# Moving the layer norm's weight and offset for chunks 2 to 7 from VectorE to ScalarE

**Profiler page.** The page is one execution under the profiler, slowest core; times in us unless marked ns, Lnnn a source line. Parts: engine busy times, 40 slices in busy tenths (PEclk is TensorE's granted clock), DMA queues, the critical chain, the costliest instruction groups (busy, mean ns, idle before and its releaser), DMA issues.

```text
span 331.2 us, 11913 instructions
## 1 busy us (share of the span) xinstructions
PE 280.2 (85%) x4969; PEld 238.5 (72%) x4969; DVE 231.1 (70%) x531; ACT 157.0 (47%) x309; POOL 136.6 (41%) x259
## 2 busy tenths in 40 slices
PE   3799999999999876846699998999999988887910
PEld 2477777888777665635568887888889988886910
DVE  4779888999998886893686759965456666654410
ACT  3368777777787675555642262221234433332200
POOL 6345554455454541400241101101137058787564
PEclk9999999999999997979799999999999999997985
DMA  6911111111111179311240101110103123333222
GB/s 202 286 31 45 41 36 36 36 37 36 36 38 40 30 239 352 98 34 34 66 126 13 34 0 32 34 32 3 32 12 85 40 58 48 40 43 39 26 24 24
DMA packets 23844, 20.65 MB, mean 62 GB/s; under 512 B 2208, under 2 KB 19872, under 8 KB 23792
## 3 DMA queue, kind: packets, MB, share of 16 engines
q1 hardware_dynamic: 20096, 17.14, 17.0%
q0 software_dynamic: 3696, 2.76, 6.3%
HBM read 14.25 MB, written 5.64 MB: 60 GB/s over the span
## 4 chain that ended last, share of the span: by engine, by line
PE 65%; DVE 13%; issue 8%; POOL 7%; DMA 2%; ACT 2%; POOLq 1%; SPq 0%; DVEq 0%
PE turned_probs L553 9%; PE turned_probs L682 8%; PE bank L568 6%; PE scores L663 5%; POOL out_rows L502 5%; PE scores L665 5%; PE scores L664 5%; PE scores L545 5%; PE bank L640 4%; PE scores L539 4%; PE bank L523 3%; POOL xe L486 2%; PE bank L584 2%; PE bank L519 2%; PE bank L520 2%
## 5 line engine op out<-in xcount | busy, mean ns | idle before, releaser
L839 ACT ACTIVATE silu<-scores 128x512 f32<-128x512 f32 (+1 forms) x60 | 32.4, 540 | 94.7 <-PE scores L665 92.4
L1149 DVE TENSOR_TENSOR gated<-silu,scores 128x512 f32<-128x512 f32 (+1 forms) x60 | 36.9, 615 | 36.6 <-ACT silu L839 33.6
L453 POOL TENSOR_TENSOR k_masked<-qk,slot_mask 128x512 f32<-128x512 f32 x32 | 33.4, 1042 | 61.3 <-issue 34.2
L663 PE MATMUL scores<-unit_parts,w_high 128*128 128x512 f32 (+1 forms) x120 | 49.3, 411 | 4.0 <-DVE unit_parts L1000 2.9
L758 ACT ACTIVATE probs_t<-turned_probs 128x1024 f32<-128x1024 f32 x32 | 32.8, 1024 | 35.5 <-PE turned_probs L553 35.5
L927 DVE TENSOR_REDUCE row_max<-scores 128x16 f32<-128x1024 f32 x32 | 39.2, 1224 | 14.1 <-PE scores L545 13.4
L682 PEld LDWEIGHTS turned_probs<-w_sb,gated 128*128 128x128 f32 x352 | 45.9, 193 | 4.0 <-DVE gated L1149 2.0
L682 PE MATMUL turned_probs<-w_sb,gated 128*128 128x128 f32 x352 | 47.0, 277 | 0.5 <-DVE gated L1149 0.4
L665 PE MATMUL scores<-unit_parts,w_low 128*128 128x512 f32 (+1 forms) x120 | 44.2, 368 | 0.0
L664 PE MATMUL scores<-unit_parts,w_high 128*128 128x512 f32 (+1 forms) x120 | 44.1, 367 | 0.0
L933 DVE TENSOR_TENSOR shifted<-scores,row_max 128x1024 f32<-128x1024 f32 x32 | 39.2, 1224 | 1.1
(11 more groups left out here) (172 smaller groups left out, 480.9 us busy)
## 6 DMA issues: line engine op xcount, KB each, us to landing
xc_t<-in_turned SPq DMA_DIRECT2D x32, 128.0 KB, 2.1
w_sb<-in_w SPq DMA_DIRECT2D x2, 1792.0 KB, 12.1
normed<-t_sb SPq DMA_DIRECT2D x8, 256.0 KB, 2.3
out_rows<-x_sb SPq DMA_DIRECT2D x8, 256.0 KB, 2.3
x_sb<-in_x SPq DMA_DIRECT2D x2, 256.0 KB, 3.7
x_sb<-in_x SPq DMA_DIRECT2D x1, 512.0 KB, 5.6
xe<-normed,from_row POOLq DMA_INDIRECT x21, 2.6
out_rows<-ye,to_row POOLq DMA_INDIRECT x21, 3.3
```

The costliest lines, as they stand in the source:

```text
L453: pool.tensor_tensor(k_masked[:, par, :, :], qk[:, par, 1, :].unsqueeze(1).to_broadcast([P, J, P]), slot_mask[:, :].unsqueeze(2).to_broadc ...
L663: pe.matmul(into, w_high[:, m % 2, k, columns], high, start=True, stop=False)
L1149: dve.tensor_tensor(gated[:, n % 2, f, 0:width], silu[:, f % 2, 0:width], bank[2 * (f % 2) + 1][:, 0:width], ALU.mult).then_inc(gated_read ...
```

**Starting point.**

- median of 3 runs: 336.22 us (335.13 to 339.11)
- the profiled execution: 333.27 us, span 331.2 us
- TensorE matmul busy: 280.2 us (85%)
- VectorE busy: 231.1 us (70%)
- ScalarE busy: 157.0 us (47%)
- GpSimd busy: 136.6 us (41%)
- mean granted TensorE clock: 0.964

**Task.**

```python
def _layernorm(x, axis=-1, eps=1e-05):
    m = jnp.mean(x, axis=axis, keepdims=True)
    v = jnp.var(x, axis=axis, keepdims=True)
    return (x - m) / jnp.sqrt(v + eps)

# x: (64, 64, 128); xattn: 16 heads of 8, scale 8 ** -0.5
x = x + xattn(_layernorm(x), ctx, ctx, mask, Wq, Wk, Wv, Wo)

def ffn(x, ln_g, ln_b, Wr, W1, W3, W2, W1s, W3s, W2s):   # x: 4096 tokens of 128
    h = (x - mu) * rsqrt(var + eps) * ln_g + ln_b
    logits = h @ Wr                                      # 7 routed experts
    top_vals, top_idx = top_k(logits, 2)
    gates = softmax(top_vals)
    # each expert takes the first CAPACITY (366) choices of it
    ye = (silu(xe @ W1) * (xe @ W3)) @ W2                # F = 512
    routed = scatter_add(ye * gate)
    shared = silu(h @ W1s) * (h @ W3s) @ W2s
    return routed + shared

x = x + ffn(_layernorm(x), ...)
```

**Modification.** ScalarE, in an activation with a scale and a bias per partition, now reads the PSUM bank of chunks 2 to 7 and writes `h_t`; VectorE did this with one operation that multiplies and adds. VectorE still scales chunks 0 and 1. ScalarE scales chunks 2 and 3 behind the silu of slot 0 and ahead of the normalising of chunk 4, chunk 4 behind the silu of slot 1 and ahead of the rounded copy of chunk 1, chunks 5 and 6 behind the silus of slots 2 and 3, and chunk 7 behind that of slot 4. Each scaling waits in addition for the one before it to be counted.

```diff
--- before.py
+++ after.py
@@ -824,6 +824,12 @@
                 at_least(act, up_done, (n - 1) * FB)
                 act.activation(unit_part(n, 0), unit_float(n), ACT.Copy).then_inc(unit_high, 1)
 
+            def scale_chunk(c):
+                act.wait_ge(t_transposed, c + 1)
+                act.wait_ge(h_ready, c)
+                act.activation(h_t[:, c * CH * P:(c + 1) * CH * P], hidden_bank(c)[:, :], ACT.Identity,
+                               scale=g_col[:, 0:1], bias=b_col[:, 0:1]).then_inc(h_ready, 1)
+
             def start_unit():
                 split_unit(0)
                 normalise_chunk(2)
@@ -841,6 +847,8 @@
 
             for f in range(FB):
                 silu_slot(0, f)
+                for c in CHUNKS_OF_SLOT[f]:
+                    scale_chunk(c)
                 if f == 0:
                     normalise_chunk(4)
                 if f == 1:
@@ -853,6 +861,8 @@
                     if f == when + 1 and n + 1 < NC + E:
                         split_unit(n + 1)
                     silu_slot(n, f)
+                    if n * FB + f == HIDDEN_SLOTS - 1:
+                        scale_chunk(NC - 1)
                     if f == 0 and NC <= n + 1 < NC + E:
                         split_weights(n + 2 - NC)
                 if n == 2:
@@ -1001,6 +1011,8 @@
                    .then_inc(unit_low, 1)
 
 
+            assert CHUNKS_OF_SLOT[HIDDEN_SLOTS - 1] == (NC - 1,)
+
             def place_tables():
                 dve.tensor_copy(lane[:, :, :], iota_i[:, :].unsqueeze(2).to_broadcast([P, P, LC]))
                 then(dve.tensor_copy(blocks[:, :, :], iota_i[:, 0:NB].unsqueeze(2).to_broadcast([P, NB, LC])))
@@ -1175,7 +1187,6 @@
             for slot in range(HIDDEN_SLOTS):
                 for c in CHUNKS_OF_SLOT[slot]:
                     keep_logits(c - 2)
-                    scale_chunk(c)
 
                     if c < 1 + NEWTON:
                         refine_scales(slice(SPLIT, NT), 1)
```

**Forecast.** The prediction took TensorE to bound the kernel where the change acts. A 0.3 us later third up-projection against up to 0.4 us less idle time summed to about nothing: 336.2 us, range 334.4 to 338.4.

**Outcome.** Slower: a run takes 1.1% more time than it did.

| | before | after |
|---|---|---|
| median | 334.95 us (330.39 to 339.11, 20 runs) | 337.82 us (333.85 to 343.29, 20 runs) |
| ratio to before, 95% interval | | 1.0112 (1.007 to 1.0153) |
| profiled execution, span | 333.27, 331.2 us | 337.48, 335.4 us |
| mean granted TensorE clock | 0.964 | 0.938 |

By the ratio the change makes the kernel slower by about 1.1%, some 3.7 us; by the medians it is 2.9 us. Some executions on this chip are slower than the rest and left out of the ratios, so a ratio need not be that of the medians (here 1.0086), and the profile of one experiment (chunk 4 normalised earlier) comes from such an execution.

What follows compares the result with a forecast made beforehand.

Steps and rivals of the forecast that it cites:

- What bounds the stretch: From 162 to 174 us TensorE bounds the kernel, busy 5.62 and 5.89 of each 6 us.
- which chunk suffers first: Slot 0: ScalarE waits for chunk 3, so normalising chunk 4 ends at 167.11 instead of 165.50.
- The bound on what the relief of VectorE could bring: Gatings 0.7 to 0.9 us earlier remove at most TensorE's 0.49 us of idle from 162 to 174 us.
- The sum of +0.3 and -0.4 us: Third up-projection's delay against less TensorE idle time from earlier VectorE gatings: about nothing, 336.2 us.
- the term: Slot 0: late chunk 4 starts TensorE's third up-projection 0.3 us after its old 167.40.
- a return to full speed at 167.89: TensorE's matmuls before the change were taken to fall from 0.50 to 0.23 us only at 167.89.
- The clock as the way to slower: New 0.5 to 1 us idle before 167.89 keeps TensorE at half speed; over 1% slower by any way: 0.09.
- a case of 339.8 us: 7 us more of TensorE at half speed would cost 3.5 us.
- The cost of one scaling: Each of six ScalarE activations from PSUM takes about 0.62 us, as out of SBUF; 3.7 us in all.
- No table load was added: ScalarE already uses the identity function between silus, so no more table loads were expected.

**Why the prediction was wrong.**

**The outcome and its cause.** The kernel became slower by 1.1% (334.95 to 337.82 us, ratio 1.0112, 1.007 to 1.0153). The cause is the order of ScalarE's program in slot 0: it scales chunk 3, for which it must wait until TensorE has turned it, ahead of normalising chunk 4, which needs only that chunk 2, whose buffer it takes, is turned and stored. That makes chunk 4 late, and where its store is slow, chunk 6 too. With all six scalings left on ScalarE and the normalising of chunk 4 put between those of chunks 2 and 3, the kernel took 333.38 us, 0.9913 of the time before (0.9874 to 0.9953): the loss turns into a gain by the order alone. With chunks 2 and 3 given back to VectorE it took 334.41 us (0.9974). With only these two on ScalarE it stayed slower, 337.76 us (1.0051, 1.0017 to 1.0085). With six spare activations that wait for nothing, and VectorE scaling as before, nothing was lost: 335.43 us (0.997, 0.9921 to 1.0019).

**What bounds the stretch, and which chunk suffers first: right.** TensorE is busy nearly throughout, and the 4.8 us taken off VectorE did not outweigh a late chunk. The text named chunk 4, behind the scaling of chunk 3, as the first to suffer, with 1.6 us of delay. A second profiled execution of the changed kernel shows 2.2 us counted from the first up-projection (7.93 against 5.71), of which 0.7 us is a first slot that ran at a lower clock than before; counted from the second up-projection it is 1.5 us (2.59 against 1.07). The bound on what the relief of VectorE could bring, 0.49 us of idle time, does not fit the kernel with the order mended, which was 1.9 us faster by the medians (335.29 to 333.38 us); why is not known.

**The sum of +0.3 and -0.4 us: wrong, and this is the step that failed.** The delay was followed to one place only, the third up-projection, and everything behind that was put at nothing. As far as that place the term was about right: in the second execution of the changed kernel the third up-projection starts 3.06 us after the second, against 2.97 before. But from the third up-projection to the sixth (unit 1's second) it took 12.23 us against 9.01. The delay has a second way. Chunk 4's buffer is stored and then used for chunk 6. In that execution the store, issued at 166.54, landed 4.30 us later; chunk 6 was begun 12.52 us after the first up-projection instead of 9.48; the silu behind it in ScalarE's queue waited too, and so did VectorE's gating and TensorE. TensorE's waits were 0.65 us for chunk 4, 1.47 us for chunk 6 and 0.64 us for the gating, 2.76 us in all; in the kernel before, the one such wait was 0.38 us. In the first profiled execution of the changed kernel the same store landed after 2.4 us, and the same stretch, third to sixth up-projection, took 8.51 us: there this second way cost nothing. With four buffers for normalised chunks, so that chunk 6 need not await chunk 4's store, 335.37 us and a ratio of 1.0046 were measured, beside 1.0137 for the changed kernel; their intervals (1.0004 to 1.0089, 1.0082 to 1.0193) overlap slightly, so that this second way carries most of the loss is likely, but not sharply measured.

**The clock of the stretch was read from one timeline, and misread.** The second up-projection, behind which chunk 4 must be ready, takes 1.4 us at full clock (six matmuls, 0.23 us apart) and 2.6 us at half clock (0.43 us apart). In the first profiled execution of the changed kernel the granted clock was 0.50 from 162 to 168 us, TensorE never waited for chunk 4, and the order looked harmless; at full clock it waits 0.65 us. The prediction also misread where the old timeline stood. It took two pieces of the chain that ended last, of 0.50 and 0.23 us, for a return to full speed at 167.89. TensorE's timeline of the kernel before shows matmuls 0.23 us apart in the second up-projection already:

```profile
159.79 0.47 PE L663 MATMUL scores<-unit_parts,w_high 128*128 128x512 f32 x1 [2.90 <-DVE unit_parts L1000]
...
164.75 0.40 PE L664 MATMUL scores<-unit_parts,w_high 128*128 128x512 f32 x1
164.98 0.39 PE L665 MATMUL scores<-unit_parts,w_low 128*128 128x512 f32 x1
...
176.41 0.50 PE L663 MATMUL scores<-unit_parts,w_high 128*128 128x512 f32 x1
```

So the stretch in which chunk 4 was awaited ran at full clock, and a new idle stretch could only make TensorE fall from there, not keep it low.

**The clock as the way to slower: the right kind, under-weighted.** The text named a new idle stretch that keeps TensorE at half speed, as a case of 339.8 us, and gave slower by over 1% a chance of 0.09. In the second execution the granted clock fell to 0.86 and then 0.50 just behind TensorE's idle stretches (busy 1.19 and 0.71 of 2 us), and the next six matmuls started 0.43 us apart and not 0.23, which is 1.2 us more. Waits of 2.76 less 0.38 us, and 1.2 us for these matmuls, make 3.6 us. From the second up-projection to the sixth this execution took 3.3 us more than before (15.29 against 11.98), the kernel before having lost some tenths elsewhere. The ratio says 3.7 us (0.0112 x 334.95), the medians 2.9; that the loss of one execution has their size is partly luck, as the first one lost only 0.15 us there (12.13 against 11.98).

**The cost of one scaling: 0.62 us assumed, 0.78 measured.** The row taken for it was a plain copy without operands per partition. The Trainium skill, ScalarE: Activation LUTs, section What ACT_TABLE_LOAD costs, gives 186 ns + 0.833 N with immediate scale and bias and about 93 ns for each pointer operand. By these figures 512 elements and two pointers make an estimate of 799 ns, beside the 778 measured, and none an estimate of 613, beside the 622 of the copy: the traces agree within 3%. It adds 0.16 us to chunk 4's delay, a small part. No table load was added, as forecast.

**The range held, the direction did not.** 337.82 us lies within the stated 334.4 to 338.4, but the text forecast no change, and the measured interval of 0.7% to 1.5% slower leaves no room for that. The range owed its width to the spread of three times, not to this way of losing time, so that it held is luck.

**What to carry to other kernels.**

When a piece of work moves to an in-order engine, list what now stands behind its wait, and follow each of these items one reuse of its buffer further, through the store that frees it. Place a piece that waits for another engine behind the pieces that are ready and whose results are wanted soon: here one exchange of two pieces took the ratio from 1.0112 to 0.9913, and the medians from 337.82 to 333.38 us. A margin read from one timeline is checked at both TensorE clocks that the trace shows.

**What the runs showed that was not expected.**

- Relief of VectorE can pay although its share of the critical chain looked small. With all six scalings on ScalarE and chunk 4 normalised ahead of the scaling of chunk 3, the kernel was 0.9% faster than before (0.9874 to 0.9953; 0.6% by the medians), where at most 0.49 us, 0.15%, had been seen as TensorE's idle time between 162 and 174 us. Its trace shows no wait of TensorE for the gatings or chunks from the second up-projection to the sixth, where the kernel before had waits for a gating of 0.38 us (a matmul) and 0.5 us (a weight load), and this stretch was 1.1 us shorter (10.87 against 11.98). That is not enough for some 2 to 3 us; whether the rest is fewer falls of the clock was not shown and stays open.
- A 256 KB store lands in 2.3 us in the median before the change. Of two issued 0.57 us apart, both took long in one execution of the changed kernel (4.3 and 4.4 us) and only the second in another (2.4 and 4.1 us). A wait on a store has to be priced with the stores beside it, and as a range.
- TensorE's clock differs from one execution to the next ahead of any change: the window from 144 to 150 us was at 0.75 before and at 0.50 after, and the first up-projection started anywhere from 158.43 to 162.90 us in eight traces, in kernels whose code up to there is the same; 158.43 and 162.63 are two executions of one kernel. One pair of profiles can put most of a difference where the change has no part.
